# Split of the first key-weight load, a store on another queue, and an earlier routing input in an attention plus soft-MoE kernel

## What was changed

There are three edits. The first 256 KB of the key weights come as two loads of 128 KB (columns of tiles 0 and 1, then of tiles 2 and 3), with a semaphore for the second; TensorE waits for the second at tile 2, ScalarE before it makes the high part. The store of the second batch is issued by ScalarE instead of SyncE. In the routing, VectorE makes batch 1's routing input ahead of the first slot maximum and moves its transposes between the two maxima, and TensorE transposes that input between the two halves of batch 0's logits.

```diff
+    s_k0_rest = sem("Wk_0_rest_loaded")
@@ sync
-        for b in range(B):
-            sp.wait_ge(s_sum, b + 1)
-            sp.dma_start(out[b], acc[:, b, :]).then_inc(s_out, 16)
+        sp.wait_ge(s_sum, 1)
+        sp.dma_start(out[0], acc[:, 0, :]).then_inc(s_out, 16)
         sp.wait_ge(s_out, 16 * B)
@@ tensor, first_keys
                 pe.wait_ge(s_k_in[0], 16)
+                if i == 2:
+                    pe.wait_ge(s_k0_rest, 16)
@@ tensor
         route_logits(0, 0)
+        transpose_x2(1)
         route_logits(0, 1)
-        transpose_x2(1)
         route_logits(1, 0)
@@ scalar, key_weight_hi
             act.wait_ge(s_k_in[c], 16)
+            if c == 0:
+                act.wait_ge(s_k0_rest, 16)
@@ scalar
-        act.dma_start(w_s[WK][:, 0, :], Wk[:, 0, :]).then_inc(s_k_in[0], 16)
+        act.dma_start(w_s[WK][:, 0, 0:2 * P], Wk[:, 0, 0:2 * P]).then_inc(s_k_in[0], 16)
+        act.dma_start(w_s[WK][:, 0, 2 * P:], Wk[:, 0, 2 * P:]).then_inc(s_k0_rest, 16)
@@ scalar, end
+        act.wait_ge(s_sum, B)
+        act.dma_start(out[1], acc[:, 1, :]).then_inc(s_out, 16)
@@ vector
         scale_residual(1)
+        routing_input(1)
         slot_max(0, 0)
-        routing_input(1)
+        move_x2(1)
         slot_max(0, 1)
-        move_x2(1)
         dispatch_inverse(0, 0)
```

## The computation

```
x = x + xattn(layernorm(x), ctx)        # 8 heads of 64, keys from ctx @ Wk, values from ctx @ Wv
# soft mixture of experts on x, E=16 experts, S=64 slots each
xr = layernorm(layernorm(x)) * g + b
logits   = einsum('bnd,esd->bnes', xr, layernorm(slot_embeds) * scale)
dispatch = softmax(logits, axis=tokens)
combine  = softmax(logits, axis=all slots)
slots = einsum('bnd,bnes->besd', xr, dispatch)
eout  = (gelu(slots @ Wg + bg) * (slots @ Wu + bu)) @ Wd + bd
x = x + combine @ eout
```

## The kernel as it stood

| what | us |
|---|---|
| median of 3 runs (168.41 to 193.67) | 168.74 |
| profiled execution, its own time | 168.22 |
| its span on the slowest core, core 4 | 166.5 |
| spans of the eight cores | 163.6 to 166.5 |
| TensorE busy | 156.4 (94%) |
| VectorE busy | 90.5 (54%) |
| ScalarE busy | 78.9 (47%) |
| GpSimd busy | 68.2 (41%) |

### Its profile

How to read it: one execution, slowest core, us unless ns; L and a number is a source line. 1 busy time by engine, 2 the same in 40 slices (tenths; PEclk the granted TensorE clock), 3 DMA queues, 4 the chain that set the end, 5 groups by cost and what they waited for, 6 DMA issues and landing times.

```text
span 166.5 us, 3748 instructions; the slowest of 8 cores (163.6 to 166.5 us)
## 1 busy us (share of the span) xinstructions
PE 156.4 (94%) x1174; PEld 137.3 (82%) x1174; DVE 90.5 (54%) x222; ACT 78.9 (47%) x197; POOL 68.2 (41%) x91
## 2 busy tenths in 40 slices
PE   5299999999999969999999999999999999999992
PEld 4259776657988967477999999999999999999991
DVE  0063697558337638963646625767456263554453
ACT  3226165756522558596464435644463446452400
POOL 1263147769821133970041146515634465156000
PEclk9999999999999999999999999999999999999999
DMA  4889999302907880000019799998998998660001
GB/s 52 222 277 232 324 321 346 149 0 49 352 14 230 248 334 15 2 0 0 4 31 351 265 337 285 308 329 248 321 362 287 262 345 325 227 249 0 0 0 55
DMA packets 6578, 32.28 MB, mean 194 GB/s; under 512 B 736, under 2 KB 3392, under 8 KB 4384
## 3 DMA queue, kind: packets, MB, share of 16 engines
q1 hardware_dynamic: 6272, 31.53, 57.6%
q10 hardware_dynamic: 288, 0.52, 1.1%
HBM read 31.82 MB, written 0.23 MB: 193 GB/s over the span
## 4 chain that ended last, share of the span: by engine, by line
PE 90%; DMA 4%; ACT 2%; issue 1%; DVE 1%; DVEq 0%; ACTq 0%
PE banks L504 34%; PE banks L315 8%; PE banks L317 7%; PE banks L316 7%; PE banks L379 4%; PE banks L414 4%; PE banks L566 4%; DMA w_raw<-in_Wk 4%; PE banks L459 3%; PE banks L487 3%; PE banks L340 3%; PE banks L427 3%; PE banks L438 2%; PE banks L363 2%; PE banks L406 1%
## 5 line engine op out<-in xcount | busy, mean ns | idle before, releaser
L504 PEld LDWEIGHTS banks<-slots,weights_raw 128*128 128x128 f32 x512 | 59.1, 192 | 1.4 <-issue 1.0
L504 PE MATMUL banks<-slots,weights_raw 128*128 128x128 f32 x512 | 59.8, 275 | 0.3 <-ACT slots L676 0.3
L1265 POOL TENSOR_TENSOR down_halves<-weights_raw,down_halves 128x512 fp32r<-128x512 f32 x30 | 37.6, 1276 | 48.3 <-ACT down_halves L676 48.3
L1053 DVE SCALAR_TENSOR_TENSOR hidden<-banks,col_in,gate 128x128 f32<-128x128 f32 x64 | 18.0, 345 | 24.4 <-PE banks L504 24.4
L770 ACT ACTIVATE gate<-banks,col_in 128x128 f32<-128x128 f32 x64 | 18.3, 369 | 12.5 <-PE banks L504 12.4
L676 ACT ACTIVATE hidden_hi<-hidden 128x512 fp32r<-128x512 f32 x15 | 9.4, 630 | 29.2 <-DVE hidden L1053 27.0
L315 PE MATMUL banks<-down_halves,hidden_hi 128*128 128x256 f32 x60 | 18.2, 303 | 0.0
L317 PE MATMUL banks<-down_halves,hidden_lo 128*128 128x256 f32 x60 | 16.9, 282 | 0.0
L316 PE MATMUL banks<-down_halves,hidden_hi 128*128 128x256 f32 x60 | 16.9, 282 | 0.0
L866 DVE TENSOR_TENSOR hidden_lo<-hidden,hidden_hi 128x512 fp32r<-128x512 f32 x15 | 10.4, 692 | 10.3 <-ACT hidden_hi L676 10.2
L676 ACT ACTIVATE down_halves<-weights_raw 128x1024 fp32r<-128x1024 f32 x15 | 15.7, 1044 | 0.0
(11 more groups left out here) (122 smaller groups left out, 232.3 us busy)
## 6 DMA issues: line engine op xcount, KB each, us to landing
weights_raw<-in_experts SPq DMA_DIRECT2D x16, 1536.0 KB, 8.9
bd_row<-in_bd SPq DMA_DIRECT2D x16, 128.0 KB, 9.4
se_in<-in_slot_embeds SPq DMA_DIRECT2D x1, 1024.0 KB, 8.3
w_raw<-in_Wk ACTq DMA_DIRECT2D x2, 256.0 KB, 6.4
Wq_s<-in_Wq SPq DMA_DIRECT2D x1, 512.0 KB, 5.3
w_raw<-in_Wv SPq DMA_DIRECT2D x1, 512.0 KB, 5.3
Wo_s<-in_Wo SPq DMA_DIRECT2D x1, 512.0 KB, 8.8
ctxT<-in_ctxT SPq DMA_DIRECT2D x2, 188.0 KB, 5.7
```

Source lines behind the costliest of these rows:

```text
L504: mm = pe.matmul(dst[:, f * R:f * R + R], wraw[:, e % RING, first:first + P], expert_slots(c, e), start=c == 0, stop=c == DC - 1)
L1053: done = dve.scalar_tensor_tensor(out=hid[:, e % 2, f, :], in0=bank(GATE_UP_BANKS[UP])[:, f * R:f * R + R], scalar=bias_of(e, UP, f), in1= ...
L1265: done = pool.tensor_tensor(wd[:, e % DOWN_RING, 1, part], source, raw(wd[:, e % DOWN_RING, 0, part]), ALU.subtract)
```

## Measured

The kernel now needs 0.58% less time.

| | before | after |
|---|---|---|
| median, us | 168.65 (15 runs) | 167.75 (15 runs) |
| ratio, 95% interval | | 0.9942, 0.992 to 0.9964 |
| profiled execution, its own time, us | 168.22 | 167.67 |
| span of its slowest core, us | 166.5 (core 4) | 165.8 (core 1) |
| spans of the eight cores, us | 163.6 to 166.5 | 162.9 to 165.8 |

The account below looks back on a forecast made before the run. The prediction took TensorE, busy 94% of the span, to bound the kernel where the change acts. From 168.7 us it subtracted 0.3 (start), 0.9 (routing) and 0.1 (end) to reach 167.4 us, range 166.7 to 168.4.

Parts of the forecast that it names:

- Routing, forecast 0.9 us: Batch 1's routing input made ahead of the maximum removes the 1.30 us wait before batch 1's logits; 0.9 us gained.
- just when: In the routing, batch 1's input ends near 57.0 us, as batch 0's first half of the logits ends, 56.9 us.
- the slot maximum of batch 0's second half comes 0.4 us later: In the routing on VectorE: this maximum is delayed 0.4 us, but what follows has over a microsecond to spare.
- TensorE is dense behind it, so it should reach the end: Behind the routing TensorE has no slack, so the 0.9 us gained there should arrive at the kernel's end.
- Start, forecast 0.3 us: First key product starts when the context lands, needing only half the first key weights; 0.3 us gained.
- the two steps under it: At the start: first key product at most 0.55 us earlier; half that gain lost if the rate rises at the same moment.
- the bound of 0.55 us: At the start: weights ended the wait at 7.22 us, context was there at 6.67 us, so at most 0.55 us earlier.
- the rest should be in time: At the start: tile 2 comes some 2.5 us after tile 0, so the remaining first key weights should arrive in time.
- its way to the slower side: Late second half and second block of key weights stall the first products beyond the routing gain: 169.2 us; no separate chance given.
- End, forecast 0.1 us: At the final stores: two issues take 0.82 us on one queue; using ScalarE's queue for one saves about 0.1 us.

## Review

### Why the prediction was right, and which term was not

The forecast was 167.4 us in 166.7 to 168.4, as a sum of 0.3 us at the start, 0.9 us in the routing and 0.1 us at the end, 1.3 us in all. Measured were 167.75 us and a gain of 1.0 us (ratio 0.9942, interval 0.992 to 0.9964). The main cause is the routing: the stretch from the first routing logits to the first expert product fell from 18.08 to 17.43 us in the mean of the eight cores, 0.5 to 0.8 us on each, and with the routing edit alone the mean span of the eight cores over the timed executions fell by 0.51 us (standard error 0.05), from 165.06 to 164.55 us.

**Routing, forecast 0.9 us: the mechanism holds, the term was mis-sized at 0.65 us.** The prediction said that batch 1's routing input was held up on VectorE by a maximum that waited for the logits, and that its transposes fit between the halves of batch 0's logits for a new wait of some 0.3 us. VectorE did make the input earlier, and the wait of 1.30 us of batch 1's logits went. On core 4, the wait of TensorE in the break between the pieces of logits fell from 1.30 to 0.40 us, where the forecast had 0.3 us left. So 0.90 us of waiting went, the forecast's figure, but the logits became only 0.60 us shorter. What the forecast left out is the handover. Before, the transposes ran right behind the logits and ended only 0.20 us after them. Now the input ended 2.15 us after the first logits began (55.88 against 53.73 us), when the half of 1.9 us was over, and not "just when" it ended. The transposes, which started 0.25 us after the input, stand in the break with their whole 0.38 us, and another 0.11 us pass before the logits go on. With the transposes put some 0.9 us of products later, the break was gone (0.03 us), the stretch was 16.80 us on all cores and the mean span 1.26 us below before. So the missing part of the term stood in this break, and nothing behind it.

The step beside it, "the slot maximum of batch 0's second half comes 0.4 us later", was also off: counted from the first logits of core 4 it came at 5.03 us instead of 3.91 us, 1.12 us later. What the prediction drew from it held all the same: the exponentials behind the following maximum still waited for it, 0.33 us on ScalarE instead of 2.05 us, and nothing was lost.

**"TensorE is dense behind it, so it should reach the end": right.** From the first expert product to the last accumulators the cores took 90.10 to 90.12 us before, and 90.12 us after but for one with 90.20 us.

**Start, forecast 0.3 us: the size was near or too large, and the two steps under it did not hold.** The prediction let the first key product start when the context lands, at most 0.55 us earlier, and halved that in case the matmul rate would rise at the same moment.

The product did start 0.62 us earlier in the mean of the cores, but mostly because the context itself landed earlier, which the bound of 0.55 us took as fixed: ScalarE's copy of the context, which waits only for its load, started at 5.13 us instead of 5.64 us. Over all profiled executions it started at 5.72 us with one load (four executions) and at 5.07 us with two (three), and at 4.54 us with four (one). Why the context lands earlier when the weights are split was not tested.

The eight first products took 4.87 us in the mean of the cores before and 4.82 us after, and over all profiled executions 5.00 and 4.88 us, so they did not take longer for starting earlier.

What took the gain back was data: the high copy of the first weights now waits for the second load and started 0.90 us later (6.98 against 6.08 us), and the low products behind it began at 10.44 us against 10.38 us. Over all profiled executions, the four with one load had the first key product at 6.19 us and the first query product at 13.58 us in the mean, the three with two loads at 5.35 and 13.30 us: 0.84 us won, 0.28 us left. The timed executions give 0.10 us of mean span (standard error 0.06) for the split alone and 0.22 us (standard error 0.08) for it on top of the other two edits. On the slowest core, which the metric counts, no gain could be told from zero (0.06 us, standard error 0.26).

The prediction said that "the rest should be in time", and named the later landing of the second half and the second block as its way to the slower side. On the slowest core after the change TensorE's third tile did wait, by 0.97 us. With two loads the later data cost 0.56 of the 0.84 us that the split brings, and with four loads the kernel became 1.6% slower.

**End, forecast 0.1 us: right.** From the last accumulators to the end it took 3.16 us in the mean of the cores instead of 3.29 us, and without the split 3.17 us. The issues took 0.35 and 0.36 us, one after the other, since the second accumulator was ready only then. In the Trainium skill, "DMA: Bandwidth & Descriptors", section "Issuing engines are not separate DMA queues", it says that starting DMAs from several engines saves only the sequencer's time to start them. The trace agrees: the 0.13 us saved are less than one issue of 0.35 us, and a store of 112 KB landed 1.9 us after its issue on either queue.

**The sum.** By the profiles 0.65 us, 0.13 us and 0.1 to 0.2 us make 0.9 to 1.0 us. By the timed executions the mean span fell by 0.51 us with the routing edit alone, by 0.65 us (standard error 0.08) with the store's beside it, and by 0.87 us (standard error 0.06) with the whole change in its second comparison (164.21 against 165.08 us). That the device time fell by 1.0 us in the first comparison fits, but its interval goes from 0.6 to 1.3 us, and the second comparison gave 167.49 against 167.84 us with an interval of the ratio from 0.9944 to 1.0009. The slowest core's span averaged 0.43 us less there (standard error 0.24), half of what the average core won. So how near the measured time came to 167.4 us is in part luck. Which core is slowest is decided in the first 15 us: in the profiled execution before, the first query product started between 11.83 and 15.01 us, and the spans less that start were 151.3 to 151.9 us on all cores.

### What to carry to other kernels

When a step is moved ahead of a wait so that its reader no longer waits, count the full handover from the end of its input to the reader's next product (here 0.25 us, 0.38 us and 0.11 us), and put it where the reader has about that much other work still in front of it. A load that is split so that its first reader can start earlier also delays everything that needs the last piece, so look at which engine reads the whole block and whether TensorE waits for that one next. With eight cores and a metric of the slowest, compare the mean span of all cores too: the standard errors of its differences were 0.05 to 0.08 us here, those of the slowest core's span about 0.25 us.

### What the runs showed that was not expected

**Four loads cost more than their issue time.** One load of 256 KB let the high copy of the first key weights start at 6.24 us (mean over the cores of four profiled executions), two of 128 KB at 6.68 us (three executions), four of 64 KB at 7.80 us (one). The same 256 KB in four loads thus landed some 1.6 us later, of which the three further issues, 1.41 us together, are most. But the mean span grew by 1.9 us: ScalarE took up the block behind them at 11.34 us on core 1, against 6.46 to 8.45 us on the eight cores of before. The Trainium skill, "DMA: Bandwidth & Descriptors", section "Rules for kernel authors", advises to coalesce small transfers, since below 64 KB one pays mostly overhead. The trace agrees in the direction, at 64 KB and partly at 128 KB already, but here most of the lateness of the block is the time of the further issues.

**Behind the data wait TensorE's clock fell on five of the eight cores.** With four loads, TensorE on core 1 stood idle for 3.1 us before the low products. Stretches of that core (us; for each engine busy us and instructions; then granted clock, DMA share, GB/s):

```profile
4.00:10.00 6.00, 5.30 (x10) 2.38 (x8) 1.17 (x5) 1.63 (x4) 1.97 (x2) 1.00 0.97 191
10.40:13.40 3.00, 0.00 (x0) 0.00 (x0) 1.33 (x3) 1.04 (x2) 0.57 (x1) 1.00 0.56 154
14.40:18.00 3.60, 3.60 (x15) 3.56 (x13) 1.57 (x3) 2.75 (x4) 1.87 (x2) 0.53 0.95 331
18.00:22.00 4.00, 4.00 (x23) 3.75 (x23) 2.65 (x5) 0.18 (x2) 0.42 (x2) 1.00 0.82 283
```

The 1.00 of the first row does not show the rate of its products: the eight first key products of this core took 5.35 us for 376 columns each, twice as long per column as the query products of the kernel before on core 4 (3.20 us for sixteen of 224). Later the granted clock and the rate go together. The granted clock was 1.00 through the wait and when work began again, then 0.53 for 3.6 us (0.50 in each microsecond from 15 to 17 us, the lower level of 1.2 GHz), and 1.00 again behind it. Products of 376 columns came 0.31 us apart in that stretch instead of 0.17 us. Cores 1, 2, 4, 5 and 6 waited 2.1 to 4.3 us, and their granted clock was 0.81 in the mean from 10 to 19 us; cores 0 and 7 waited 0.6 and 1.2 us and kept 1.00, but core 3 waited 2.5 us and kept 1.00 too, so the length of the wait alone does not decide. From the first low product to the first query product it took 3.80 to 4.15 us on the five cores and 2.53 to 2.83 us on the other three. Before, all cores kept 1.00 there and took 2.6 to 3.2 us. The Trainium skill, "TensorE: Matmul & The Clock Gate", section "What's actually happening", describes an effective 1.2 GHz after idleness and 2.4 GHz under load; the granted clocks of 0.50 behind the wait and 1.00 later agree with these two, and core 3 shows that a wait need not bring it down. The slower stretch, a microsecond or more on each of the five cores, is a part of why the four loads cost more than expected. How much of the later landing comes from the smaller pieces and how much from the later issue was not tested.
